# An adaLN attention and mixture block: the long value product in two parts, projections two steps earlier, softmax scale folded into W_Q

## The chip, the cores and the metric

One core of one Trainium2 chip runs one program. The core has five engines that work side by side and meet only at semaphores: TensorE (PE, matrix products), VectorE (DVE), ScalarE (ACT), GpSimd (POOL) and SyncE (SP, which issues the DMA transfers here). The metric is the time of one execution in microseconds (us), as the device measures it; lower is better.

## What is computed

```python
# x: (2, 1024, 256); 16 heads of 128; mod from silu(c) @ wmod; everything float32
h = layernorm(x) * (1 + ca) + sa
q, k, v = h @ W_Q + b_Q, h @ W_K + b_K, h @ W_V + b_V        # per head
scores = q @ k.T / sqrt(128), causal mask, softmax over the row
z = attn @ v;  out = z @ W_O (summed over heads) + b_O
x = x + ga * out
h = layernorm(x) * (1 + cb) + sb
x = x + gb * mixture(h)        # router picks 2 of 8 experts, each x @ Wa[e] @ Wb[e]
```

## The kernel before, in words

Three blocks follow one another, each with a program of its own for every engine: `prepare` (weights and layer norm), `attend` (attention, from about 26 us to 917 us of the execution) and `experts`. A float32 product is made of three matmuls of rounded parts (high by high, high by low, low by high; `product`), so nearly every operand is split: ACT takes a finished bank of PSUM to its high part, DVE subtracts that for the low part.

`attend` goes over 8 **pairs** of heads (`i`); pairs 1 to 6 are one hardware loop (`Fori`) on each engine, pairs 0 and 7 are written out. A pair has 4 **units** (`u`: batch `u // 2`, head `u % 2`), a unit has 8 **steps** (`q`: 128 rows of queries). In step `q` each engine does the following, strictly in the order of its program:

- PE: the scores of the tile two steps on (`score`, 128 rows by up to (q+1)*128 columns, into one of two `s_tile`s, once the exponential that used it is done), and then the **pieces** that a table lists for the step.
- DVE: maximum of the tile two steps on (`maximum`), reciprocal of the row sum of the tile one step on (`invert`), the low parts of the pieces, and the low half of the probabilities of tile `q` (`half_lo`).
- ACT: exponential of the tile one step on, then the high parts of the pieces.
- POOL: the high half of the probabilities of the tile one step on (`half_hi`), the addition of projected output, and three times in a pair the splitting of weights (`split_weights`).
- SP: the transposition of both halves of tile `q` by DMA into `pT`.

The tables are `PIECES_EVEN` for units 0 and 2 and `PIECES_ODD` for units 1 and 3. An entry is (step, kind, number). `proj` 0 to 3 make the query and key of the *next* unit (two halves of 512 rows each), `v` and `wo` are value and output projections, and `z` is the product of probabilities and values: `z` 0 is the first half of this unit's rows, with 4 blocks, and `z` 1 the second half of the unit before, with 8 blocks and twice the rows' history. All pieces but `z` alternate between two banks (`p_bank`), and `bank_free` lets PE begin one only when the piece before it in that bank has been taken out. The takers of `z` come one step later than its making (`late`).

One hand-over matters for what follows. The query and key weights of the next pair are in SBUF early, but they share `w_qkv` with those in use; POOL splits them at step 0 of unit 3, once the last projection of this pair is made, and PE waits for that (`w_split`) ahead of `proj` 0 of unit 3, since that is the first projection of the next pair.

In `maximum` the mask is added to the diagonal block of the score tile and its maximum taken in one custom instruction, the rest of the row is reduced by a second, and a third one combines both and multiplies by -SCALE. The exponential applies SCALE to its input.

## Time and profile before

| | |
|---|---|
| median of 3 runs | 1038.4 us (1038.29 to 1039.34) |
| the profiled execution: its own time, its span | 1038.75 us, 1036.3 us |
| PE busy | 938.3 us (91% of the span), 5441 matmuls |
| DVE busy | 822.2 us (79%) |
| ACT busy | 484.5 us (47%) |
| POOL busy | 533.2 us (51%) |
| mean granted clock of PE | 0.975 of full |
| DMA | 94.79 MB, queue of SP 43.9% of 16 engines |

The rows below come from one profiled execution, whose span leaves out some 2.5 us of the time that is measured around it. Times in rows are us from the span's start. "Idle before" is how long the engine had nothing to do ahead of the instruction, and the name behind it is what ended that.

### The profile page before, as it was taken

The page shows a single profiled execution, that of the slowest core. Times are in us where ns is not written, and L with a number is a line of the kernel's source. Part 1 is how long each engine was busy: PE and PEld are TensorE (multiplying, and loading weights), DVE is VectorE, ACT ScalarE, POOL GpSimd, SP SyncE. Part 2 cuts the span into 40 slices and gives each one's busy share as a digit, 9 for nine tenths or more (in the row PEclk, how much of TensorE's full clock was granted, in tenths as well). Part 3 has the DMA queues.
Part 4 walks back from the last instruction along what each step waited for, and adds up shares of the span by engine and source line. Part 5 has one row for each costly group of instructions (what it writes and reads, how often), then busy time and mean ns, then how long its engine had stood idle before and what let it go on. Part 6 is the DMA issues. An engine that isn't in the chain of part 4 may idle for free. (4 is left out here: it accounts for less than half of the span.)

```text
span 1036.3 us, 20025 instructions
## 1 busy us (share of the span) xinstructions
PE 938.3 (91%) x5441; PEld 742.0 (72%) x5441; DVE 822.2 (79%) x2178; ACT 484.5 (47%) x953; POOL 533.2 (51%) x723
## 2 busy tenths in 40 slices
PE   6889998999999999998999899989998996888997
PEld 5777776776777777776777677767776775667886
DVE  7698887887788778887888688878878889768676
ACT  2465554544454445454554455545544444333432
POOL 2156645564555455554646455645564557345534
PEclk9899999999999999999999999999999998799999
DMA  5255455546444445445444544454447553520001
GB/s 173 58 90 94 89 131 93 92 92 125 96 91 92 89 113 100 87 86 123 97 86 91 126 95 92 85 125 91 92 91 137 124 93 72 90 71 1 22 21 41
DMA packets 322100, 94.79 MB, mean 91 GB/s; under 512 B 312432, under 2 KB 318704, under 8 KB 321904
## 3 DMA queue, kind: packets, MB, share of 16 engines
q1 hardware_dynamic: 322032, 94.08, 43.9%
q8 instruction: 19, 0.31, 0.1%
q14 instruction: 49, 0.40, 0.1%
HBM read 16.42 MB, written 2.10 MB: 18 GB/s over the span
## 5 line engine op out<-in xcount | busy, mean ns | idle before, releaser
L682 POOL TENSOR_SCALAR halves<-probs,inv_sum 128x128 f16<-128x128 f32 (+7 forms) x256 | 216.1, 844 | 401.9 <-issue 237.6
L963 ACT ACTIVATE probs<-s_tile,neg_max 128x128 f32<-128x128 f32 (+7 forms) x256 | 189.3, 739 | 218.3 <-DVE neg_max L1075 217.6
L1120 DVE SCALAR_TENSOR_TENSOR halves<-probs,inv_scaled,halves 128x128 f16<-128x128 f32 (+7 forms) x256 | 245.1, 958 | 8.9 <-POOL inv_scaled L684 8.6
L790 PE MATMUL s_tile<-k_hi,q_hi 128*128 128x512 f32 (+3 forms) x384 | 140.4, 366 | 24.7 <-ACT probs L963 24.2
L1071 DVE TENSOR_REDUCE m_rest<-s_tile 128x1 f32<-128x128 f32 (+6 forms) x224 | 153.1, 683 | 0.0
L790 PE MATMUL z_bank<-pT,v_hi 128*128 128x512 f16 (+3 forms) x384 | 127.1, 331 | 12.2 <-DMA pT<-halves 6.2
L791 PE MATMUL s_tile<-k_lo,q_hi 128*128 128x512 f32 (+3 forms) x384 | 134.6, 351 | 0.0
L792 PE MATMUL s_tile<-k_hi,q_lo 128*128 128x512 f32 (+3 forms) x384 | 133.9, 349 | 0.0
L1068 DVE CUSTOM_DVE_ANT_0 s_tile<-s_tile,mask 128x128 f32<-128x128 f32 x256 | 74.5, 291 | 68.1 <-PE s_tile L792 57.8
L791 PE MATMUL z_bank<-pT,v_hi 128*128 128x512 f16 (+3 forms) x384 | 126.7, 330 | 0.0
L790 PE MATMUL p_bank<-h_hi,w_qkv_hi 128*128 128x512 f32 x256 | 106.3, 415 | 20.1 <-POOL w_qkv_lo L706 10.2
L792 PE MATMUL z_bank<-pT,v_lo 128*128 128x512 f16 (+3 forms) x384 | 123.5, 330 | 0.0
L790 PEld LDWEIGHTS s_tile<-k_hi,q_hi 128*128 128x128 f32 x384 | 73.9, 193 | 44.8 <-ACT probs L963 35.9
L791 PE MATMUL p_bank<-h_lo,w_qkv_hi 128*128 128x512 f32 x256 | 102.1, 399 | 0.0
L792 PE MATMUL p_bank<-h_hi,w_qkv_lo 128*128 128x512 f32 x256 | 101.7, 397 | 0.0
L692 POOL TENSOR_TENSOR acc<-acc,projected 128x512 f32<-128x512 f32 x60 | 93.2, 1553 | 0.0
L684 POOL TENSOR_SCALAR inv_scaled<-inv_sum 128x1 f32<-128x1 f32 x256 | 91.4, 357 | 0.0
L790 PE MATMUL p_bank<-w_o_hi,z_hi 128*128 128x256 f32 x256 | 76.8, 300 | 7.8 <-DVE z_lo L1128 7.6
L791 PEld LDWEIGHTS s_tile<-k_lo,q_hi 128*128 128x128 f32 x384 | 74.2, 193 | 8.5
L792 PEld LDWEIGHTS s_tile<-k_hi,q_lo 128*128 128x128 f32 x384 | 73.7, 192 | 8.3
L972 ACT ACTIVATE q_hi<-p_bank,biases 128x512 fp32r<-128x512 f32 x64 | 44.1, 689 | 75.4 <-issue 56.6
L790 PE MATMUL p_bank<-w_qkv_hi,h_hi 128*128 128x256 f32 x256 | 74.6, 292 | 3.5 <-DVE q_lo L1099 3.0
(227 smaller groups left out, 2161.1 us busy)
## 6 DMA issues: line engine op xcount, KB each, us to landing
pT<-halves SPq DMA_TRANSPOSE x512, 2.6
raw<-in_wqkv SPq DMA_DIRECT2D x7, 768.0 KB, 4.9
raw<-in_wo SPq DMA_DIRECT2D x8, 256.0 KB, 2.8
out<-acc SPq DMA_DIRECT2D x3, 512.0 KB, 3.0
acc<-in_x SPq DMA_DIRECT2D x2, 512.0 KB, 5.1
wm<-in_wmod SPq DMA_DIRECT2D x1, 1024.0 KB, 9.1
acc<-in_x SPq DMA_DIRECT2D x1, 1024.0 KB, 11.4
x_first<-in_x SPq DMA_DIRECT2D x1, 1024.0 KB, 6.8
```

What stands on the lines that cost most here:

```text
L682: pool.tensor_scalar(halves[s][:, 0, 0:q + 1, :], probs[s][:, 0:(q + 1) * P].rearrange("p (k n) -> p k n", n=P), inv_sum[:, s:s + 1], P_SC ...
L684: pool.tensor_scalar(inv_scaled[:, s:s + 1], inv_sum[:, s:s + 1], P_SCALE, None, ALU.mult).then_inc(S["inv_scaled"], 1)
L692: pool.tensor_tensor(dst, dst, projected[k % 2][:, :], ALU.add).then_inc(S["wo_added"], 1)
L790: mm(dst, a[0], b[0], start=start, stop=False)
L791: mm(dst, a[0], b[1], start=False, stop=False)
L792: return mm(dst, a[1], b[0], start=False, stop=stop)
L963: nc.scalar.activation(probs[s][:, 0:w], s_tiles[q % 2][:, 0:w], ACT.Exp, bias=neg_max[:, s:s + 1], scale=SCALE, accum_out=row_sum[:, s:s ...
L972: nc.scalar.activation(dst[0][:, :], bank[:, :], ACT.Identity, bias=bias_of(kind, i, u % 2)).then_inc(S["proj_hi"], 1)
L1068: v.tensor_tensor_reduce(out=diag, in0=diag, in1=mask[:, :], scale=1.0, scalar=-3e38, op0=ALU.add, op1=ALU.max, accum_out=m_diag[:, s:s + ...
L1071: v.tensor_reduce(out=m_rest[:, s:s + 1], in_=t[:, 0:q * P], axis=AX.X, op=ALU.max).then_inc(S["partial_max"], 1)
L1120: v.scalar_tensor_tensor(out=halves[s][:, 1, 0:q + 1, :], in0=probs[s][:, 0:(q + 1) * P].rearrange("p (k n) -> p k n", n=P), scalar=inv_sc ...
```

## The change

Four things change. (1) `z` 1 is made in two parts: the first 4 blocks (`za`) at step 2, the rest (`z`) at step 3, so that a score tile stands between; before, all 8 stood at step 4. Its takers move from step 5 to step 4. (2) `proj` 0 and 1 move from steps 2 and 3 to steps 0 and 1, and `proj` 0 now makes the key and `proj` 1 the query. In odd units `v` 2 moves from step 6 to 3 and `v` 3 from 7 to 6. (3) SCALE is multiplied into W_Q and b_Q: a POOL instruction per pair, in place on the raw weights, ahead of their split, and one in `prepare`, on which the first copy of ACT now waits. (4) DVE adds the mask by a plain addition, does `invert`, and then takes one negated maximum over the whole row.

```diff
-PIECES_EVEN = [(0, "wo", 0), (1, "wo", 1), (2, "proj", 0), (3, "proj", 1), (4, "z", 1), (5, "z", 0),
+PIECES_EVEN = [(0, "wo", 0), (0, "proj", 0), (1, "wo", 1), (1, "proj", 1), (2, "za", 1), (3, "z", 1), (5, "z", 0),
                (6, "wo", 2), (6, "proj", 2), (7, "proj", 3), (7, "wo", 3)]
-PIECES_ODD = [(0, "v", 0), (1, "v", 1), (2, "proj", 0), (3, "proj", 1), (4, "z", 1), (5, "z", 0),
-              (6, "v", 2), (6, "proj", 2), (7, "proj", 3), (7, "v", 3)]
+PIECES_ODD = [(0, "v", 0), (0, "proj", 0), (1, "v", 1), (1, "proj", 1), (2, "za", 1), (3, "z", 1), (3, "v", 2), (5, "z", 0),
+              (6, "proj", 2), (6, "v", 3), (7, "proj", 3)]
...
-PIECES_END = [(2, "h2", 0), (3, "h2", 1), (4, "z", 1), (5, "z", 0), (5, "router", 0),
+PIECES_END = [(2, "h2", 0), (3, "h2", 1), (4, "za", 1), (4, "z", 1), (5, "z", 0), (5, "router", 0),
...
 # prepare, POOL
+                pool.wait_ge(w_in[0], 16)
+                pool.tensor_scalar(raw[:, part(0)], raw[:, part(0)], SCALE, 1.0, ALU.mult, ALU.mult).then_inc(wq_scaled, 1)
 # prepare, ACT
                 for kind in range(3):
                     act.wait_ge(w_in[kind], 16)
+                    if kind == 0:
+                        act.wait_ge(wq_scaled, 1)
...
-            return [(0, 0, q_half[0]), (1, 0, k_first[u % 2]), (1, 1, k_second), (0, 1, q_half[1])][k]
+            return [(1, 0, k_first[u % 2]), (0, 0, q_half[0]), (1, 1, k_second), (0, 1, q_half[1])][k]
 # attend, POOL
                         if (u, q) == (3, 0) and not last:
+                            wait_apart(pool, pool_spare, (S["raw_qkv_in"], 16 * (i + 1)), (S["w_split"], wsplit_to(i, 1)))
+                            pool.tensor_scalar(raw_qkv[:, 0, :], raw_qkv[:, 0, :], SCALE, 1.0, ALU.mult, ALU.mult).then_inc(S["wq_scaled_in"], 1)
+                            wait(pool, S["wq_scaled_in"], i + 1)
                             for kind in range(2):
...
 # attend, DVE
-                    v.tensor_tensor_reduce(out=diag, in0=diag, in1=mask[:, :], scale=1.0, scalar=-3e38, op0=ALU.add,
-                                           op1=ALU.max, accum_out=m_diag[:, s:s + 1]).then_inc(S["partial_max"], 1)
-                    if q:
-                        v.tensor_reduce(out=m_rest[:, s:s + 1], in_=t[:, 0:q * P], axis=AX.X,
-                                        op=ALU.max).then_inc(S["partial_max"], 1)
...
-                    v.tensor_scalar(neg_max[:, s:s + 1], m_diag[:, s:s + 1], other[:, s:s + 1], -SCALE,
-                                    ALU.max, ALU.mult).then_inc(S["max_ready"], 1)
+                def mask_diagonal(i, u, q):
+                    wait_apart(dve, dve_spare, (S["scores"], tiles_to(i, u, q)))
+                    diag = s_tiles[q % 2][:, q * P:(q + 1) * P]
+                    v.tensor_tensor(diag, diag, mask[:, :], ALU.add).then_inc(S["masked"], 1)
...
+                    wait(dve, S["masked"], tiles_to(i, u, q))
+                    v.tensor_reduce(out=neg_max[:, s:s + 1], in_=s_tiles[q % 2][:, 0:(q + 1) * P], axis=AX.X,
+                                    op=ALU.max, negate=True).then_inc(S["max_ready"], 1)
...
                         if ahead:
-                            maximum(*after(i, u, q, AHEAD))
+                            mask_diagonal(*after(i, u, q, AHEAD))
                         if more:
                             invert(*after(i, u, q, 1))
+                        if ahead:
+                            maximum(*after(i, u, q, AHEAD))
```

Where this moves instructions is seen best at the start of unit 3 in the loop. On PE before, the last products of `v` 0 (left operand `w_qkv`, 256 columns) are followed by the score tile 3 and by `v` 1:

```order
L790 MATMUL p_bank<-w_qkv_hi,h_hi 128x256
L791 MATMUL p_bank<-w_qkv_lo,h_hi 128x256
L792 MATMUL p_bank<-w_qkv_hi,h_lo 128x256
L82 REGISTER_ALU
L790 MATMUL s_tile<-k_1_hi,q_hi 128x512 [waits exp_done]
L791 MATMUL s_tile<-k_1_lo,q_hi 128x512
L792 MATMUL s_tile<-k_1_hi,q_lo 128x512
L790 MATMUL p_bank<-w_qkv_hi,h_hi 128x256 [waits wo_out]
```

On PE in the changed kernel, at the same place of the program, `proj` 0 (512 columns) and with it the wait for POOL's split stand right behind `v` 0:

```order
L799 MATMUL p_bank<-w_qkv_hi,h_hi 128x256
L800 MATMUL p_bank<-w_qkv_lo,h_hi 128x256
L801 MATMUL p_bank<-w_qkv_hi,h_lo 128x256
L82 REGISTER_ALU [waits wo_out]
L799 MATMUL p_bank<-h_hi,w_qkv_hi 128x512 [waits w_split]
L800 MATMUL p_bank<-h_lo,w_qkv_hi 128x512
L801 MATMUL p_bank<-h_hi,w_qkv_lo 128x512
```

What moved is the row that waits for `w_split`: it stood 24 rows later, behind score tile 3, `v` 1 and score tile 4. POOL at the same place (`acc` is the sum of projected outputs, `raw` the weights as loaded), before:

```order
L692 TENSOR_TENSOR acc<-acc,projected 128x512 [waits wo_out]
L92 ISA
L704 CAST w_qkv_hi<-raw 128x512 [waits proj_psum,mask_ready]
L706 TENSOR_TENSOR w_qkv_lo<-raw,w_qkv_hi 128x512 [waits w_hi]
L704 CAST w_qkv_hi<-raw 128x512 [waits proj_psum,mask_ready]
L82 REGISTER_ALU
L706 TENSOR_TENSOR w_qkv_lo<-raw,w_qkv_hi 128x512 [waits w_hi]
```

and POOL in the changed kernel:

```order
L698 TENSOR_TENSOR acc<-acc,projected 128x512 [waits wo_out]
L92 ISA
L732 TENSOR_SCALAR raw<-raw 128x512 [waits w_split,raw_qkv_in,mask_ready]
L92 ISA [waits wq_scaled_in]
L710 CAST w_qkv_hi<-raw 128x512 [waits proj_psum,mask_ready]
L712 TENSOR_TENSOR w_qkv_lo<-raw,w_qkv_hi 128x512 [waits w_hi]
```

One instruction came in ahead of the split, and the split did not move. DVE at the head of a step, before (the custom instruction has two rows, L1068):

```order
L92 ISA
L1068 ISA s_tile,m_diag<-s_tile,mask 128x128 [waits scores,mask_ready]
L1068 ISA m_diag 128x1
L1071 TENSOR_REDUCE m_rest<-s_tile 128x1
L82 REGISTER_ALU
L1075 TENSOR_SCALAR neg_max<-m_diag,m_rest 128x1 [waits partial_max]
L1081 RECIPROCAL inv_sum<-row_sum 128x1 [waits exp_done]
```

and DVE in the changed kernel, to the end of that step:

```order
L92 ISA
L1086 TENSOR_TENSOR s_tile<-s_tile,mask 128x128 [waits scores,mask_ready]
L1097 RECIPROCAL inv_sum<-row_sum 128x1 [waits exp_done]
L1091 TENSOR_REDUCE neg_max<-s_tile 128x1 [waits masked]
L82 REGISTER_ALU
```

The reciprocal, which waits for an exponential, now stands ahead of the maximum instead of behind it.

## Rows read from the trace of the kernel before

**Rows 1.** Busy time of a stretch inside the loop: PE, PEld, DVE, ACT, POOL, then clock, DMA share, GB/s

```profile
280.00:400.00 120.00, 112.86 (x649) 87.38 (x648) 96.95 (x260) 58.64 (x119) 66.05 (x92) 0.99 0.47 97
```

**Rows 2.** PE timeline: first score matmul of units 2, 3, 0, 1 and 2

```profile
304.10 0.34 PE L790 MATMUL s_tile<-k_hi,q_hi 128*128 128x384 f32 x1
...
330.06 0.34 PE L790 MATMUL s_tile<-k_hi,q_hi 128*128 128x384 f32 x1
...
357.13 0.34 PE L790 MATMUL s_tile<-k_hi,q_hi 128*128 128x384 f32 x1
...
386.24 0.34 PE L790 MATMUL s_tile<-k_hi,q_hi 128*128 128x384 f32 x1
...
411.54 0.34 PE L790 MATMUL s_tile<-k_hi,q_hi 128*128 128x384 f32 x1
```

**Rows 3.** PE timeline, units 3 to 2: waits, in brackets idle time and its end

```profile
332.50 0.40 PE L790 MATMUL s_tile<-k_hi,q_hi 128*128 128x512 f32 x1
...
337.21 0.50 PE L790 MATMUL p_bank<-h_hi,w_qkv_hi 128*128 128x512 f32 x1 [1.43 <-POOL w_qkv_lo L706]
...
363.88 0.80 PE L790 MATMUL s_tile<-k_hi,q_hi 128*128 128x512 f32 x1 [2.45 <-ACT probs L963]
...
408.61 0.50 PE L790 MATMUL p_bank<-h_hi,w_qkv_hi 128*128 128x512 f32 x1 [0.54 <-DVE v_lo L1105]
...
416.50 0.50 PE L790 MATMUL s_tile<-k_hi,q_hi 128*128 128x512 f32 x1 [0.72 <-ACT probs L963]
```

**Rows 4.** POOL timeline at the start of unit 3

```profile
330.42 0.38 POOL L682 TENSOR_SCALAR halves<-probs,inv_sum 128x128 f16<-128x128 f32 x1 [3.35 <-issue]
...
330.93 2.32 POOL L692 TENSOR_TENSOR acc<-acc,projected 128x512 f32<-128x512 f32 x1
333.20 0.61 POOL L704 CAST w_qkv_hi<-raw 128x512 fp32r<-128x512 f32 x1
...
335.89 1.26 POOL L706 TENSOR_TENSOR w_qkv_lo<-raw,w_qkv_hi 128x512 fp32r<-128x512 f32 x1
```

**Rows 5.** DVE timeline: at the start of unit 3, and behind the loop's edge

```profile
330.11 0.15 DVE L1081 RECIPROCAL inv_sum<-row_sum 128x1 f32<-128x1 f32 x1
...
362.16 0.30 DVE L1068 CUSTOM_DVE_ANT_0 s_tile<-s_tile,mask 128x128 f32<-128x128 f32 x1 [2.10 <-issue]
```

**Rows 6.** Stretches of 2 us behind two stalls of PE (columns as in rows 1); the stall between

```profile
365.00:367.00 2.00, 2.00 (x8) 1.71 (x7) 0.79 (x3) 0.30 (x2) 1.73 (x3) 0.50 0.70 253
...
873.48 0.87 PE L887 MATMUL p_bank<-ident,xn_first 128*128 128x128 f32 x3 [4.92 <-DVE xn_first L1169]
...
878.00:880.00 2.00, 2.00 (x9) 1.53 (x8) 2.00 (x4) 1.45 (x2) 1.55 (x2) 0.69 0.00 0
```

**Rows 7.** Groups of instructions: count, busy us, mean ns of one, idle time before them

```profile
L963 ACT ACTIVATE probs<-s_tile,neg_max 128x128 f32<-128x128 f32 (+7 forms) x256 | 189.3, 739 | 218.3 <-DVE neg_max L1075 217.6
...
L1071 DVE TENSOR_REDUCE m_rest<-s_tile 128x1 f32<-128x128 f32 x32 | 9.1, 285 | 0.0
...
L1075 DVE TENSOR_SCALAR neg_max<-m_diag,m_rest 128x1 f32<-128x1 f32 x224 | 48.0, 214 | 8.0
...
L1619 DVE TENSOR_TENSOR up_lo<-p_bank,up_hi 128x512 fp32r<-128x512 f32 x32 | 21.9, 689 | 27.2 <-ACT up_hi L1428 27.1
...
L682 POOL TENSOR_SCALAR halves<-probs,inv_sum 128x512 f16<-128x512 f32 x32 | 23.5, 734 | 13.9 <-issue 8.7 <-DVE inv_sum L1081 5.2
```

**Rows 8.** Transposing transfers: their number, and median us from issue to landing

```profile
pT<-halves SPq DMA_TRANSPOSE x512, 2.6
```

**Rows 9.** Timelines of ACT, POOL and PE in prepare

```profile
9.61 1.91 ACT L344 ACTIVATE w_qkv_hi<-raw 128x512 fp32r<-128x512 f32 x3 [6.99 <-DMA raw<-in_wqkv]
...
12.95 1.01 POOL L332 TENSOR_TENSOR rstd<-var,power 128x4 f32<-128x4 f32 x1 [5.04 <-DVE var L433]
...
12.19 0.76 PE L385 MATMUL p_bank<-squares,ones_r 128*128 128x256 f32 x2
...
13.55 3.57 PE L367 MATMUL p_bank<-csilu,wm 128*128 128x2 f32 x16 [0.59 <-DMA wm<-in_wmod]
```

More of the change, by code:

```diff
@@ L64, in numbered @@
 def numbered(pieces):
-    others = [p for p in pieces if p[1] != "z"]
-    return [(None if p[1] == "z" else others.index(p), p) for p in pieces]
+    others = [p for p in pieces if p[1] not in ("za", "z")]
+    return [(others.index(p) if p in others else None, p) for p in pieces]
 def pieces_of(first, last, u):
@@ L297, in prepare @@
         ones_ready, wv_squared, bound_in, norm_psum = (sem(n) for n in ("ones_ready", "wv_squared", "bound_in", "first_norm_psum"))
+        wq_scaled = sem("wq_scaled")
         chain = sem("prep_chain")
@@ L463, in _ @@
                 dve.wait_ge(bias_in, 16)
+                v.tensor_scalar(biases[:, 0, :], biases[:, 0, :], SCALE, None, ALU.mult)
                 bound_values(nc, v, link, g, norm_bank[:, 0:2 * DH], 0)
@@ L504, in attend @@
         mask = sbl("mask", [P, P])
-        m_diag, m_rest, neg_max, row_sum, inv_sum, inv_scaled = (
-            sbl(n, [P, SLOTS]) for n in ("m_diag", "m_rest", "neg_max", "row_sum", "inv_sum", "inv_scaled"))
+        neg_max, row_sum, inv_sum, inv_scaled = (
+            sbl(n, [P, SLOTS]) for n in ("neg_max", "row_sum", "inv_sum", "inv_scaled"))
         x_first, xn_first = g["x_first"], g["xn_first"]
@@ L560, in target @@
         def target(i, u, what, k):
-            if what == "z":
+            if what in ("za", "z"):
                 return (i, u) if k == 0 else before_unit(i, u)
@@ L848, in out_project, with attend_part, attend_first @@
                     last.then_inc(S["wo_psum"], 1)
-                def attend_values(bank, i, u, c):
+                def attend_part(bank, i, u, c, part, blocks):
+                    head = u % 2
+                    for k in part:
+                        q0 = max(0, k - HT * c) * P
+                        last = product(bank[:, q0:HALF], cut(vals[u // 2], slice(None), k, slice(head * DH, (head + 1) * DH)),
+                                       [pT[c][:, k, n, q0:HALF] for n in range(2)], k == 0, k == blocks - 1)
+                    return last
+                def attend_first(bank, i, u, c):
                     b, head = divmod(u, 2)
@@ L857, in attend_values @@
                         wait(pe, S["v_lo"], v_to(i, b, 3))
-                    blocks = HT * (c + 1)
-                    for k in range(blocks):
-                        q0 = max(0, k - HT * c) * P
-                        last = product(bank[:, q0:HALF], cut(vals[b], slice(None), k, slice(head * DH, (head + 1) * DH)),
-                                       [pT[c][:, k, n, q0:HALF] for n in range(2)], k == 0, k == blocks - 1)
+                    return attend_part(bank, i, u, c, range(HT), HT * (c + 1))
+                def attend_values(bank, i, u, c):
+                    if c == 0:
+                        last = attend_first(bank, i, u, c)
+                    else:
+                        last = attend_part(bank, i, u, c, range(HT, QT), QT)
                     last.then_inc(S["z_psum"], 1)
@@ L894, in route @@
                     router(nc, logits_in(bank), full[n], square[n], raw_r, ones).then_inc(S["logits_first"], 1)
-                MAKE = {"proj": project, "v": values, "wo": out_project, "z": attend_values, "h1": transpose_h1,
+                MAKE = {"proj": project, "v": values, "wo": out_project, "za": attend_first, "z": attend_values, "h1": transpose_h1,
                         "h2": transpose_h2, "router": route}
@@ L905, in pair @@
                         for n, what, k in pieces:
-                            if what != "z":
+                            if n is not None:
                                 bank_free(pe, i, u, n, first, last)
-                            elif not last and (u, k) == (NORMS_AT[0], 0):
+                            elif not last and (u, what, k) == (NORMS_AT[0], "z", 0):
                                 wait(pe, S["bound_chain"], 4 * i + 1)
@@ L946, in _ @@
                 pair(PAIRS - 1, False, True)
+                attend_first(z_bank[1], PAIRS - 1, UNITS - 1, 1)
                 attend_values(z_bank[1], PAIRS - 1, UNITS - 1, 1)
@@ L1221, in pair @@
                         for n, what, k in pieces:
-                            if what != "wo" or last and u == UNITS - 1:
+                            if what in TAKE and (what != "wo" or last and u == UNITS - 1):
                                 TAKE[what](bank_of(n, k), *target(i, u, what, k), k)
@@ L1239, in _ @@
                 for q in range(AHEAD):
+                    mask_diagonal(0, 0, q)
                     maximum(0, 0, q)
```

14 lines of the change are left out of this document (4 added, 10 removed).

## The prediction, made before the changed kernel ran

> **What bounds the kernel now.** I began with the busy time of a stretch inside the loop. PE is busy for 112.86 of 120 us, at a clock of 0.99; DVE follows with 96.95 [rows 1]. So PE sets the pace. An edit can win at most PE's idle time, and a wait of PE costs its full length. Then I read PE's timeline from the first score matmul of one unit to that of the next, which gives the length of each unit: unit 2 takes 330.06 - 304.10 = 25.96 us, unit 3 27.07, unit 0 29.11, unit 1 25.30 [rows 2]. They hold nearly the same matmuls, so their differences are waits. PE's timeline names them [rows 3]:
>
> - unit 3: 1.43 at `proj` 0, until POOL has split the next weights;
> - unit 0: 2.45 at the score tile of step 2, which needs the exponential of tile 2. DVE was late with its maximum: it sat idle 2.10 with no releaser, just behind the branch of its loop [rows 5]. PE, ACT and POOL show no such hole there;
> - unit 1: 0.54 at `proj` 3, until `v_lo` has emptied the bank;
> - unit 2: 0.72 at the score tile of step 2.
>
> Unit 0 loses more than it waits: behind the stall PE's clock is granted at 0.50 (1.2 of 2.4 GHz) in 365 to 367 us [rows 6]. A unit without waits would take about 25.30 - 0.54 = 24.8. Unit 0 stands 4.3 above that: 2.45 of wait, about 1.4 of slow clock, and small ones. A pair is 107.4 by these lengths, 99.2 without waits.
>
> **The split against the earlier projection.** This is the largest term. POOL's order at the start of unit 3 is: high half of tile 0 (330.42), projected sum (330.93 to 333.25), then the splits of query and key weights, 333.20 to 335.89 + 1.26 = 337.15 [rows 4]. PE starts `proj` 0 at 337.21, that is at once. Before that it had run score tile 2, `v` 0 (done at 332.50), score tile 3, `v` 1 and score tile 4 [rows 2, 3]. In the changed order `proj` 0 stands right behind `v` 0, so in the same clock PE would arrive at 332.50. POOL's end does not come nearer: the split follows `proj` 3 of unit 2, which stays at step 7, and the same projected sum. It moves out by the scaling of W_Q, a one-input instruction over 128x512 for which the nearest row is 734 ns [rows 7]. So PE waits 337.15 + 0.7 - 332.50 = 5.4 instead of 1.43. Bounds: the reciprocal that lets POOL begin is now ahead of its maximum, which may bring POOL forward by up to the 285 and 214 ns of reduction and combination [rows 7]; or DVE arrives later by up to 0.8, since its heaviest steps now lie closer to the end of the unit. So the wait is 4.9 to 6.2, and I keep 5.4. Behind PE stand score tile 3 and all after it; ACT, DVE and SP run dry behind that. Nothing covers it.
>
> A wait of this length also costs clock. The nearest row is the 4.92 stall that ended at 873.48; the clock was still short of full at 0.69 in 878 to 880, some 5 us later, so about 5 us at half speed lose 2.5. Behind the 2.45 stall it was 1.4 [rows 3, 6]. I take 2.0, between them and nearer neither. The Trainium skill ("TensorE: Matmul & The Clock Gate", section "Terms") prices throttled time at its length times (1 - K/N), one half here, and the trace agrees with the 0.50 it shows. The page speaks against this change: it trades short waits for one long one.
>
> Unit 3 then: 27.07 - 1.43 + 5.4 + 2.0, less 0.3 for small waits that a DVE with time to catch up no longer causes = 32.7, so +5.7. The split exists in pairs 0 to 6: 7 x 5.7 = **+40**.
>
> **Steps 0 and 1 filled with projections.** In unit 0 PE brings 3.4 us of work per step in steps 0 and 1 instead of 2 (a score tile, a `wo` and now a `proj`; a `proj` is about 1.45). So it comes to the score tile of step 2 some 2.9 later, and the 2.45 wait for the exponential is gone. But `proj` 1 now wants the bank of `proj` 0, whose low part stands on DVE behind the same loop edge: DVE is past its edge 362.16 - 357.13 = 5.0 into unit 0 [rows 2, 5], perhaps 0.4 later in the new order, plus maximum and low part (1.5), which is 6.9, when PE wants it at 5.5. That leaves a wait of 1.4. It should cost no clock: unit 3, with its 1.43, is only 27.07 - 24.8 = 2.3 above the bare length. Unit 0: 29.11 - 2.45 - 1.4 + 1.4, less 0.6 of small waits = 26.1, so -3.0. The loop goes back five times (into pairs 2 to 6): **-15**; the other two written-out edges have 1 us to gain each: **-2**. Unit 2 loses its 0.72 and about 0.4 more: 8 x -1.1 = **-9**.
>
> **The value product in two parts.** PE's work is the same, 24 matmuls. Its first part needs the second-half tiles of the unit before to have landed 1.8 us earlier in PE's work than now; DVE ends the last of them about 3 us into the unit, landing takes 2.6 [rows 8], and PE comes at about 7.8: hidden, by 2 us. What is new is step 4, which holds a score tile only (1.2 us of PE), while steps 3 to 5 are DVE's long ones (wide maxima, wide halves, `z_lo`: about 2.5 each). In even units my count has DVE just in time. In odd units `v` 2 at step 3 makes DVE wait for PE and ACT ahead of `half_lo(3)`, which delays the landing that `z` 0 needs, and the bank for `proj` 3. I count 1.5 of new waits for unit 1 against the 0.54 removed: 8 x 1.0 = **+8** (bounds 0 and +16). For unit 3 DVE's extra time makes up for it.
>
> **The maximum.** Removed per tile: 214 ns for the combination and the wait for it, and the accumulator read; added: 128 more columns in the reduction, for which 285 ns is the whole of a 128-column one [rows 7]. The mask addition is bounded by the custom instruction it replaces, 0.30 [rows 5], and by nothing. From the start of the mask to the result, 0.21 of combination goes and at most 0.285 of reduction comes, while the reduction must now wait for the mask addition to end: between 0.1 gained and 0.2 lost per tile, or -26 to +50 us over 256 tiles if all of it were on PE's path. PE has two score tiles in flight, which covers it: **0**. In the other direction, the maximum now stands behind a reciprocal that waits for the exponential of the tile before. If that exponential is late, DVE idles; I count up to 0.5 at steps 6 and 7, included in the +8.
>
> By the Trainium skill ("VectorE: DVE Perf Modes", section "The TRN2 errata") a float32 `tensor_tensor` takes (N + 151) / 0.96 ns, an estimate of 291 for N = 128; for 512 columns it gives 691 and the trace has 689 [rows 7]. By it the mask addition costs what the custom instruction did.
>
> **Prepare.** ACT's first copy stood at 9.61; now it waits for POOL's scaling, which follows the second power, done at 12.95 + 1.01 = 13.96, so it comes at 14.7, 5.1 later [rows 7, 9]. The squares of W_V stand behind the copies, and PE's product with them (12.19) moves to 17.3. PE's long chain of small products stands behind it. The idle 0.59 before 13.55 takes up part of the shift: 4.5 if this chain sets the end of `prepare`, 0 if something else does by more. I take **+3**, nearer the chain, since it is long.
>
> **The sum.** +40 - 15 - 2 - 9 + 8 + 0 + 3 = +25 on the span of 1036.3, so 1061; with the 2.45 that lie around it the profiled execution gives 1064, and as the median lay 0.35 below its 1038.75, I say **1063 us**.
>
> **Rivals.** (B) *The stall is absorbed: faster.* The same waits are PE's only loss; if every other one vanished, a pair would be 99.2 + (5.4 - 0.3) + 1.4 = 105.9 against 107.4, or with the wait at its lower bound and the clock held 103.7. That gives -1.5 to -3.7 per pair, some -20, and about 1018. For it speaks that DVE has slack in total (97 of 120). Against it: DVE's work comes in lumps at steps 3 to 6, and the loop edge stays. It decides if the waits left over in a pair besides the split sum to under 1.5; I count 4 or more. (C) *It cancels.* Short clock penalty (1.4), lower bound of the wait, no new waits in odd units: 7 x 4.3 - 26 + 0 = +4, about 1042. (D) *DVE's order becomes the bound.* If the maximum behind the reciprocal costs 0.5 in half of all tiles and this reaches PE, 128 x 0.5 = 64 less what waits overlap, some +20 on the forecast: 1083. For it speaks that ACT waited 217.6 us for this maximum, nearly all of its idle time there [rows 7]. Against it: PE has two tiles in flight. (E) *The clock holds through the stall*, as behind the 1.43 wait: 14 less, 1049; its length speaks against it.
>
> **How the numbers follow.** Forecast (1046 to 1076) 0.60, D 0.12, C 0.14 (half of it within 0.2%, half above), B 0.14. A measurement of this kernel tells about 0.2%, or 2 us, from no change. So slower 0.60 + 0.12 + 0.07 = 0.79, same 0.07, faster 0.14. The range reaches through C and most of D: 1036 to 1086, which leaves out B and some 0.04 above. E lies within the forecast.
>
> **What would show it.** In the profile after: PE waits at the first `h_hi,w_qkv_hi` matmul of unit 3 for POOL `w_qkv_lo`, 4.9 to 6.2 us, 7 times (it is now the largest wait of PE), with clocks of 0.5 behind it; unit 3 is 31 to 34 long and unit 0 about 26. The score wait behind DVE's loop edge has gone, and `proj` 1 waits there instead. ACT's first copy starts at about 14.7. I am wrong if POOL's split ends much earlier relative to PE, or if units 0 to 2 fall to 24.8 each.

## The result and the profile after

The changed kernel takes 1125.3 us (median of 4 runs, 1120.0 to 1126.9) against 1038.9 before: ratio 1.079, 95% interval 1.075 to 1.084. The forecast was 1063, slower by 25; it was slower by 86, and outside the range. The profiled execution has a span of 1122.4 us at a mean clock of 0.954, against 1036.3 at 0.975.

The same stretch as in [rows 1], in the changed kernel (PE, PEld, DVE, ACT, POOL, clock, DMA share, GB/s):

```profile
280.00:400.00 120.00, 104.44 (x581) 81.17 (x582) 83.57 (x169) 52.44 (x106) 52.53 (x82) 0.94 0.45 91
```

Every engine does less in the 120 us, PE 104.44 instead of 112.86. So no engine became the bound: PE waits more. For whom, the list of its waits says (total us, times, longest):

```profile
PE z_bank L799 <- DMA pT<-halves: 50.1, 31, 2.8
PE p_bank L799 <- POOL w_qkv_lo L712: 33.9, 7, 4.9
PE s_tile L799 <- ACT probs L984: 20.6, 30, 2.5
PE p_bank L799 <- DVE k_lo L1115: 16.1, 9, 3.1
```

Before, the first was 6.2 us in 6 times, the second 10.2, the third 24.2, the fourth 0.5. The second was forecast. The first is the surprise: 31 waits in 32 units, for the landing of the transposed halves that `z` 0 reads (landing: the moment at which a transfer's data are all in place).

PE's timeline has the lengths of the units (starts of units 1, 2, 3, 0 and 1, as in [rows 2]):

```profile
302.01 0.34 PE L799 MATMUL s_tile<-k_hi,q_hi 128*128 128x384 f32 x1
...
328.92 0.34 PE L799 MATMUL s_tile<-k_hi,q_hi 128*128 128x384 f32 x1
...
356.45 0.34 PE L799 MATMUL s_tile<-k_hi,q_hi 128*128 128x384 f32 x1
...
390.27 0.34 PE L799 MATMUL s_tile<-k_hi,q_hi 128*128 128x384 f32 x1
...
420.57 0.34 PE L799 MATMUL s_tile<-k_hi,q_hi 128*128 128x384 f32 x1
```

And the waits between them, which answer to [rows 3]:

```profile
322.23 0.39 PE L799 MATMUL z_bank<-pT,v_hi 128*128 128x512 f16 x1 [1.65 <-DMA pT<-halves]
...
348.29 0.38 PE L799 MATMUL z_bank<-pT,v_hi 128*128 128x512 f16 x1 [1.77 <-DMA pT<-halves]
...
363.87 0.79 PE L799 MATMUL p_bank<-h_hi,w_qkv_hi 128*128 128x512 f32 x1 [4.87 <-POOL w_qkv_lo L712]
...
383.59 0.38 PE L799 MATMUL z_bank<-pT,v_hi 128*128 128x512 f16 x1 [1.66 <-DMA pT<-halves]
...
398.90 0.80 PE L799 MATMUL p_bank<-h_hi,w_qkv_hi 128*128 128x512 f32 x1 [2.54 <-DVE k_lo L1115]
...
412.42 0.38 PE L799 MATMUL z_bank<-pT,v_hi 128*128 128x512 f16 x1 [1.54 <-DMA pT<-halves]
```

I added up all units of one kind from their first score matmuls, leaving out the last unit, which ends the loop over pairs. That is the ledger of the loss:

| us | before | after | difference | forecast |
|---|---|---|---|---|
| 8 units 0 | 220.1 | 231.8 | +11.7 | -17 |
| 8 units 1 | 205.2 | 217.7 | +12.5 | +8 |
| 8 units 2 | 206.7 | 217.6 | +10.9 | -9 |
| 7 units 3 | 189.4 | 239.0 | +49.6 | +40 |
| ahead of the first unit | 41.2 | 42.2 | +1.0 | +3 |

They sum to 85.7 of the 86.1 us by which the span grew. Unit 3 was nearly forecast. Of the 61 us missed, 49 lie in units 0 and 2, whose gain never came, 10 in unit 3 and 4 in unit 1; 2 go the other way.

**Why `z` 0 waits.** It needs the low half of tile 3, which DVE makes at step 3, and its transposition. SP's timeline has the transposing instructions of the high and the low half of tile 3 in unit 2, and the view of tile `pT` between 343 and 349 us the time from an instruction's start to its landing:

```profile
344.10 1.19 SPq L652 DMA_TRANSPOSE pT<-halves  x1
...
345.45 1.19 SPq L652 DMA_TRANSPOSE pT<-halves  x1
...
DMA to landing us min/median/max: 2.3/2.5/2.6
```

DVE's timeline over units 1 and 2 (302.01 to 356.45) up to the low half of tile 3 in unit 2:

```profile
314.20 0.30 DVE L1086 TENSOR_TENSOR s_tile<-s_tile,mask 128x128 f32<-128x128 f32 x1 [0.97 <-PE s_tile L801]
...
318.04 0.75 DVE L1121 SCALAR_TENSOR_TENSOR v_lo<-p_bank,v_scale,v_hi 128x512 f16<-128x512 f32 x1 [2.55 <-ACT v_hi L998]
318.70 0.74 DVE L1136 SCALAR_TENSOR_TENSOR halves<-probs,inv_scaled,halves 128x512 f16<-128x512 f32 x1
...
328.73 1.14 DVE L1136 SCALAR_TENSOR_TENSOR halves<-probs,inv_scaled,halves 128x896 f16<-128x896 f32 x1
...
337.24 0.75 DVE L1115 SCALAR_TENSOR_TENSOR q_lo<-p_bank,biases,q_hi 128x512 fp32r<-128x512 f32 x1 [1.56 <-ACT q_hi L993]
...
340.26 0.42 DVE L255 TENSOR_REDUCE size_of<-z_bank 128x1 f32<-128x256 f32 x1 [0.81 <-PE z_bank L890]
...
343.73 0.74 DVE L1136 SCALAR_TENSOR_TENSOR halves<-probs,inv_scaled,halves 128x512 f16<-128x512 f32 x1
```

The same two halves in unit 2 of the kernel before (its start is 304.10), and `z` 0 there on PE:

```profile
301.78 1.14 DVE L1120 SCALAR_TENSOR_TENSOR halves<-probs,inv_scaled,halves 128x896 f16<-128x896 f32 x1
...
317.51 0.94 DVE L1120 SCALAR_TENSOR_TENSOR halves<-probs,inv_scaled,halves 128x512 f16<-128x512 f32 x1
```

```profile
321.46 0.38 PE L790 MATMUL z_bank<-pT,v_hi 128*128 128x512 f16 x1 [0.18 <-issue]
```

In unit 1 DVE waits 0.97 for score tile 5 and then 2.55 for `v` 2, which now stands at step 3 behind the second part of `z` 1; the low half of tile 3 comes after both. In unit 2 DVE is late from the start: the half of tile 6 of the unit before begins 0.19 ahead of the unit, where it began 2.32 ahead. It then waits for what was moved ahead, 1.56 for `proj` 1 and 0.81 for the small product behind the first part of `z` 1. So the low half of tile 3 ends 15.55 into the unit instead of 14.35. PE comes to `z` 0 at 17.6 instead of 17.2, and from the end of the half to `z` 0 it takes 348.29 - 344.47 = 3.8.

Of these, 1.0 is SP's queue: the half is ready at 344.47, while SP transposes the high half until 345.29 and starts on the low one at 345.45. It lands at 347.91, 2.5 behind that start, and PE goes on 0.4 later. So the half of tile 3 is not the only late one in unit 2. SP takes its transpositions in order, and they stand back to back from the low half of tile 2 on, which DVE ended 13.7 into the unit instead of 11.6. The landing moved by these 2.0, more than by the 1.2 of tile 3's own half. Before, the margin was nothing already: the half landed at 321.11, and `z` 0 began at 321.46. In unit 1 SP is not late: its transposition starts 0.08 behind the half, which itself ends 17.4 into the unit instead of 12.5.

### The profile page after: what moved, and what is told of

It is laid out like the page before. It is cut to its first block and busy times, and to the rows that moved or that the text cites. A ratio compares the mean times of both kernels' runs of the same rounds, so it can differ in the third digit from the quotient of the medians.

```text
span 1122.4 us, 19359 instructions
## 1 busy us (share of the span) xinstructions
PE 958.1 (85%) x5441; PEld 761.0 (68%) x5441; DVE 801.8 (71%) x1699; ACT 480.4 (43%) x953; POOL 496.4 (44%) x731
## 3 DMA queue, kind: packets, MB, share of 16 engines
q1 hardware_dynamic: 322032, 94.08, 41.2%
## 5 line engine op out<-in xcount | busy, mean ns | idle before, releaser
L688 POOL TENSOR_SCALAR halves<-probs,inv_sum 128x128 f16<-128x128 f32 (+7 forms) x256 | 191.7, 749 | 521.1 <-issue 360.8
L1136 DVE SCALAR_TENSOR_TENSOR halves<-probs,inv_scaled,halves 128x128 f16<-128x128 f32 (+7 forms) x256 | 227.3, 888 | 0.3
L1091 DVE TENSOR_REDUCE neg_max<-s_tile 128x1 f32<-128x128 f32 (+7 forms) x256 | 193.6, 756 | 11.2 <-issue 11.2
L799 PE MATMUL z_bank<-pT,v_hi 128*128 128x512 f16 (+3 forms) x384 | 127.7, 333 | 51.2 <-DMA pT<-halves 50.1
L799 PE MATMUL s_tile<-k_hi,q_hi 128*128 128x512 f32 (+3 forms) x384 | 144.3, 376 | 20.6 <-ACT probs L984 20.6
L799 PE MATMUL p_bank<-h_hi,w_qkv_hi 128*128 128x512 f32 x256 | 112.7, 440 | 53.3 <-POOL w_qkv_lo L712 33.9
L1115 DVE SCALAR_TENSOR_TENSOR k_lo<-p_bank,biases,k_hi 128x512 fp32r<-128x512 f32 x64 | 48.0, 750 | 93.5 <-ACT k_hi L993 93.5
L1086 DVE TENSOR_TENSOR s_tile<-s_tile,mask 128x128 f32<-128x128 f32 x256 | 75.0, 293 | 46.7 <-PE s_tile L801 45.3
L799 PEld LDWEIGHTS z_bank<-pT,v_hi 128*128 128x128 f16 x384 | 37.8, 98 | 90.5 <-issue 53.5
L799 PEld LDWEIGHTS p_bank<-h_hi,w_qkv_hi 128*128 128x128 f32 x256 | 51.1, 199 | 66.9 <-POOL w_qkv_lo L712 30.4
L998 ACT ACTIVATE v_hi<-p_bank,v_scale 128x512 f16<-128x512 f32 x64 | 44.0, 687 | 107.8 <-issue 75.2
L1121 DVE SCALAR_TENSOR_TENSOR v_lo<-p_bank,v_scale,v_hi 128x512 f16<-128x512 f32 x64 | 47.9, 749 | 56.8 <-ACT v_hi L998 56.8
L993 ACT ACTIVATE k_hi<-p_bank,biases 128x512 fp32r<-128x512 f32 x64 | 44.0, 688 | 90.1 <-PE p_bank L801 85.4
```

Of the source, the lines that this page charges most:

```text
L688: pool.tensor_scalar(halves[s][:, 0, 0:q + 1, :], probs[s][:, 0:(q + 1) * P].rearrange("p (k n) -> p k n", n=P), inv_sum[:, s:s + 1], P_SC ...
L799: mm(dst, a[0], b[0], start=start, stop=False)
L993: nc.scalar.activation(dst[0][:, :], bank[:, :], ACT.Identity, bias=bias_of(kind, i, u % 2)).then_inc(S["proj_hi"], 1)
L998: nc.scalar.activation(vals[b][0][:, 2 * k:2 * k + 2, :].rearrange("p t n -> p (t n)"), bank[:, :], ACT.Copy, scale=v_scale[:, bass.ds(i, ...
L1086: v.tensor_tensor(diag, diag, mask[:, :], ALU.add).then_inc(S["masked"], 1)
L1091: v.tensor_reduce(out=neg_max[:, s:s + 1], in_=s_tiles[q % 2][:, 0:(q + 1) * P], axis=AX.X, op=ALU.max, negate=True).then_inc(S["max_ready ...
```

## The experiments

Ratios are to the kernel before as it was measured beside each run; its median was 1038.9 to 1043.7 us.

**One part alone: the softmax part.** Parts 3 and 4 on the old tables:

```diff
-PIECES_EVEN = [(0, "wo", 0), (0, "proj", 0), (1, "wo", 1), (1, "proj", 1), (2, "za", 1), (3, "z", 1), ...
+PIECES_EVEN = [(0, "wo", 0), (1, "wo", 1), (2, "proj", 0), (3, "proj", 1), (4, "za", 1), (4, "z", 1), ...
```

> The scaled W_Q and the one negated maximum alone (parts 3 and 4 of the change), with the old tables and the whole value product at step 4. Theory A (the losses are PE's: the wait for the weight split and score tiles that come late because of the tables) expects little from this part: the scaling took 1.48 us on POOL in the changed kernel, so PE's wait of 1.43 ahead of the next pair's first projection becomes about 2.9, seven times, +10, and prepare +3; 1045 to 1058. Theory B (the reciprocal ahead of the maximum makes DVE the bound) expects most of the loss here: 1075 or more. Behind the loop's edge DVE should idle 3.5 in two holes, if that comes from the new order of DVE, and 2.1 in one hole, if it comes from the tables.

Measured: 1054.9 us, ratio 1.013 (1.009 to 1.018). Units 1 to 3 of pairs 2 to 6 are no longer than before (24.73, 25.90, 27.00 against 25.31, 25.96, 27.08); unit 0 alone went from 28.07 to 31.68. On DVE there stands, right behind its loop's branch, in place of the one hole of [rows 5]:

```profile
366.37 0.30 DVE L1086 TENSOR_TENSOR s_tile<-s_tile,mask 128x128 f32<-128x128 f32 x1 [1.63 <-issue]
...
369.24 0.56 DVE L1091 TENSOR_REDUCE neg_max<-s_tile 128x1 f32<-128x384 f32 x1 [2.50 <-issue]
```

Two holes with no releaser, 4.1 us instead of 2.1. The time lies within what was expected, but by luck: the split wait is 1.9 a pair and not 2.9, `prepare` costs nothing, and the loss is the edge, +18 us in the units 0.

**One part alone: the value product in two parts**, on the kernel before:

```diff
-... (3, "proj", 1), (4, "z", 1), (5, "z", 0), ...
+... (2, "proj", 0), (2, "za", 1), (3, "proj", 1), (3, "z", 1), (5, "z", 0), ...
```

> The value product in two parts at steps 2 and 3 alone (part 1), all else as before. Theory A: the first part now stands ahead of the score tiles of steps 3 and 4, which come 2.6 later, so the high and low halves of tile 3 come later and the product of step 5 waits for their landing by 1 to 2 us per unit: 32 units, +20 to +45; 1060 to 1085. Theory B expects nothing of it: 1036 to 1042.

Measured: 1065.7 us, ratio 1.023 (1.017 to 1.030). Units 1, 2 and 3 each grew by 0.7 to 1.0, and the landing wait by 20 us:

```profile
PE z_bank L788 <- DMA pT<-halves: 26.7, 22, 3.2
```

All of these stand at `z` 0, and ten more waits there (10.8 us in all, against 5.0 in 2 times before) end with DVE's `z_lo`. What I had called hidden, the landing for the first part of `z` 1, is hidden: PE waits for none there. What fails is `z` 0, for which I had no new wait in even units.

**One part alone: the projections in steps 0 and 1** (with `v` 2 and `v` 3 moved as in the change), `z` 1 whole at step 4, the old softmax:

```diff
-PIECES_EVEN = [(0, "wo", 0), (1, "wo", 1), (2, "proj", 0), (3, "proj", 1), (4, "z", 1), (5, "z", 0), ...
+PIECES_EVEN = [(0, "wo", 0), (0, "proj", 0), (1, "wo", 1), (1, "proj", 1), (4, "za", 1), (4, "z", 1), (5, "z", 0), ...
```

> The projections in steps 0 and 1, key before query, and the value projections moved (part 2) alone, the value product whole at step 4, softmax as before. Theory A: the wait for the weight split is about 4.7 - 0.8 = 4.0 with the slow clock behind it (in the changed kernel 4.87, of which the scaling is at most 1.48), +5 per pair, +35; the score tiles of steps 2 and 3 come later too, which may cost another 1 per unit: 1070 to 1105. Theory B: 1060 at most.

Measured: 1104.7 us, ratio 1.062 (1.057 to 1.066). Unit 3 went to 32.6, unit 0 to 30.0 with no second hole on DVE, and PE waits 31.1 us for the split. The three parts alone lose 1.3, 2.3 and 6.2%, together 9.8; the whole loses 7.9. So they overlap by a fifth.

**The change without the early projections of unit 3** (a table of its own for unit 3):

```diff
-PIECES = [PIECES_EVEN, PIECES_ODD]
+PIECES_THREE = [(0, "v", 0), (1, "v", 1), (2, "proj", 0), (2, "za", 1), (3, "proj", 1), (3, "z", 1), (3, "v", 2), ...
+PIECES = [PIECES_EVEN, PIECES_ODD, PIECES_EVEN, PIECES_THREE]
```

> The changed kernel, but with unit 3's first two projections back at steps 2 and 3, a table of its own for that unit. Unit 3 took 33.8 us and should go to 27 to 29: seven times 5 to 7, so 1125 - 42 = 1083 (1075 to 1092). If the wait for the split were the whole cause, it would be 1045 or less. If the lost time came back as another wait, over 1100.

Measured: 1089.2 us, ratio 1.048 (1.043 to 1.053). Unit 3 fell from 34.3 to 29.4 and the split wait from 33.9 to 13.3 us. 20.6 us less of wait bring 36 us. Most of the rest is clock, as the stretches of 2 us around the stall show (PE busy, granted clock, DMA share, GB/s) in the changed kernel:

```profile
362.00:364.00 2.00, 0.13 (x1) 0.50 0.07 15
364.00:366.00 2.00, 2.00 (x5) 0.50 0.00 0
366.00:368.00 2.00, 2.00 (x7) 0.55 0.00 0
368.00:370.00 2.00, 2.00 (x17) 1.00 0.00 0
```

The clock was at 0.50 (1.2 of 2.4 GHz) when the stall ended at 363.87 and full from 368: about 4 us at half speed, 2.0 lost, as forecast; seven times that is 14, and with 20.6 it makes 35. That this meets 36 is in part luck: by the unit lengths 32.6 us were gained in the units 3 and 6.3 in the units 0, where less of the lower clock stands too (13.7 us instead of 23.9), and 2.4 were lost in the units 1.

**`z` 0 at step 6** instead of step 5, in every unit:

```diff
-... (5, "z", 0), (6, "wo", 2), (6, "proj", 2), (7, "proj", 3), ...
+... (6, "wo", 2), (6, "proj", 2), (6, "z", 0), (7, "proj", 3), ...
```

> The changed kernel with z 0 issued at step 6, behind proj 2, instead of step 5; all else as changed (1125.3 us). Theory A says that the 50 us at z_bank behind the landings are a matter of place: tile 3's halves land 1.7 us after TensorE comes to z 0, and proj 2 (over 2.5 us of work) ahead of it covers that. The landing wait falls from 50 us to under 10 and the time to 1080 to 1100, at most 30 units x 1.7 us = 50 less. Rival L (late chain) says that the landing wait is only where TensorE meets a vector engine that is late by itself: the wait moves to score tiles or to proj 2's and proj 3's followers, and the time stays at 1115 to 1130.

Measured: 1093.8 us, ratio 1.049 (1.041 to 1.056). The landing wait fell from 50.1 to 2.8 us; the waits for an exponential rose from 20.6 to

```profile
PE s_tile L797 <- ACT probs L982: 56.9, 59, 2.5
```

So both theories saw a part: of 47 us, 36 came back as waits at the score tiles, since DVE is the late one. Yet 31 us were gained, 17 of them in the units 3: POOL ended its split there 5.6 into the unit instead of 7.4, and the split wait fell from 33.9 to 25.0 us. So 9 us of the gain, and the clock that goes with them, are the split wait's and not the landing wait's. The units 1 and 2 give 6 and 7.

**`z` 1 one step later**, and with it `v` 2 ahead of both parts:

```diff
-... (1, "proj", 1), (2, "za", 1), (3, "z", 1), (3, "v", 2), (5, "z", 0), ...
+... (1, "proj", 1), (3, "v", 2), (3, "za", 1), (4, "z", 1), (5, "z", 0), ...
```

> The changed kernel with the first part of z 1 at step 3 and the second at step 4, one step later each. Score tile 5 is then issued without the first part (some 2.6 us) ahead of it, the vector engine's half_lo of tile 3, which stands behind the mask of tile 5, comes as much earlier, and z 0 at step 5 finds it landed. Theory A: landing wait from 50 us to under 15, time 1080 to 1095, near the sum of the early projections alone (1.062) and the loop edge. Rival L: the place of z 1 is of no matter once the projections are early, 1115 to 1130.

Measured: 1096.3 us, ratio 1.052 (1.044 to 1.059): 29 us gained, just outside the 1080 to 1095 expected, and a landing wait of 20.5 us in 16 times. The wait went in units 1 and 3 (unit 1 from 26.90 to 25.39), where `v` 2 no longer holds DVE. In unit 2 it stayed at 1.6: score tile 5 came 1.7 earlier there, the low half of tile 3 only 0.2. The expectation that DVE would come as much earlier as the tile was wrong; in unit 2 DVE is late by its own queue, with the projections ahead, and the low half of tile 2, behind which SP's queue stands, came no more than 0.2 earlier either.

**The softmax part in DVE's old order** (mask, maximum, reciprocal).

```diff
                         if ahead:
                             mask_diagonal(*after(i, u, q, AHEAD))
+                            maximum(*after(i, u, q, AHEAD))
                         if more:
                             invert(*after(i, u, q, 1))
-                        if ahead:
-                            maximum(*after(i, u, q, AHEAD))
```

> s1_softmax_only (1054.9 us) with the vector engine's order mask, maximum, reciprocal, as the kernel before has its maximum whole ahead of the reciprocal. Theory E (edge): the loss of 1.3% sits at the loop's edge, where two holes of 1.5 to 2.5 us stand behind the vector engine's branch in place of one of 2.1, whatever the order behind the branch: time 1050 to 1060. Theory O (order): the reciprocal between mask and maximum delays the negated maximum and so the exponential; with the old order the time falls to 1038 or below.

Measured: 1060.0 us, ratio 1.018 (1.011 to 1.025). The order is not the whole loss, but it moves it. The second hole comes with the new order: here DVE has one of 2.1 per edge again, and unit 0 fell to 29.0. In exchange unit 3 rose to 29.0, with the split wait up to 2.4.

**The softmax part with DVE's loop written out.**

```diff
-                with dve.Fori(1, PAIRS - 1) as i:
+                for i in range(1, PAIRS - 1):
                     pair(i, False, False)
```

> s1_softmax_only (1054.9 us) with the vector engine's loop over the six inner pairs written out, so that its program has no branch; the other engines keep theirs. Theory E: both holes behind the branch go, unit 0 falls from 31.5 to about 27, five or six times, and the time from 1054.9 to 1025 to 1035, below the kernel before. Theory O: the branch is innocent, time 1050 to 1058 still. If holes come up elsewhere in straight code, the time stays and they are seen in the vector engine's rows without a releaser.

Measured: 1035.9 us, ratio 0.994 (0.990 to 0.997), 19 us less than with the loop. The holes are gone from DVE, unit 0 is 27.06; unit 3 is 28.1 instead of 27.0. The edge was the whole loss of that part.

**The scaling earlier**, far from the splits:

```diff
-                        if (u, q) == (3, 0) and not last:
+                        if (u, q) == (2, 4) and not last:
                             wait_apart(pool, pool_spare, (S["raw_qkv_in"], 16 * (i + 1)), (S["w_split"], wsplit_to(i, 1)))
                             pool.tensor_scalar(raw_qkv[:, 0, :], ...).then_inc(S["wq_scaled_in"], 1)
+                        if (u, q) == (3, 0) and not last:
```

> The changed kernel with the scaling of the key-side input (the 128x512 multiplication of 1.48 us on GpSimd) at step 4 of unit 2 instead of in front of the two splits at the start of unit 3. Theory A: the wait at w_qkv_lo in unit 3 falls from 4.9 us by 1.48 + 0.27 us to 3.1, seven times, and the clock may stay up in more of them: 1125 falls to 1105 to 1115. Rival P: GpSimd waits for its data (projections 2 and 3 of unit 2 must have read the old weights) and not for its own work, so the wait stays near 4.9 and the time within 5 us of 1125.

(What is scaled is the query weight; the expectation's "key-side" is a slip.) Measured: 1116.0 us, ratio 1.071 (1.067 to 1.074), 9 us less, where 10 to 20 were expected. The split wait fell from 4.87 to 4.0, half of the way to 3.1. Where the other half went is seen on POOL, first in the changed kernel and then in this one:

```profile
356.86 1.28 POOL L698 TENSOR_TENSOR acc<-acc,projected 128x512 f32<-128x512 f32 x1
358.22 1.48 POOL L732 TENSOR_SCALAR raw<-raw 128x512 f32<-128x512 f32 x1
359.97 0.61 POOL L710 CAST w_qkv_hi<-raw 128x512 fp32r<-128x512 f32 x1 [0.27 <-POOL raw L732]
```

```profile
580.23 0.62 POOL L732 TENSOR_SCALAR raw<-raw 128x512 f32<-128x512 f32 x1
...
592.48 1.28 POOL L698 TENSOR_TENSOR acc<-acc,projected 128x512 f32<-128x512 f32 x1
593.71 1.60 POOL L710 CAST w_qkv_hi<-raw 128x512 fp32r<-128x512 f32 x1
```

The scaling takes 0.62 in quiet and 1.48 here; when it is gone, the cast behind takes 1.60 instead of 0.61. The 0.9 belong to the place. DVE's widest half stands beside it:

```profile
357.16 2.06 DVE L1136 SCALAR_TENSOR_TENSOR halves<-probs,inv_scaled,halves 128x1024 f16<-128x1024 f32 x1
```

Elsewhere the same instruction takes 1.28 (the row at 392.45 further on). DVE's starts during POOL's addition and lasts 0.8 longer; POOL's next starts as the addition ends and lasts 0.9 longer: as if each had waited for the one that began first. In [rows 4] it was the addition that took 2.32: DVE's wide half had begun 0.1 ahead of it, at 330.83, and took 1.27. The Trainium skill ("SBUF — State Buffer", section "Who interferes with whom") states that a VectorE instruction with two SBUF inputs contends with a GpSimd instruction that reads SBUF, by an exclusive lock, and that the order of issue decides who waits. The trace agrees: whichever began first, the addition at 356.86 or the half at 330.83, took no longer than the 1.28 it takes elsewhere.

**The kernel before with DVE's loop written out.**

> The kernel before with the vector engine's inner loop written out, the other engines' loops as they are. Theory E: its single hole of 2.1 us behind the branch (10.1 us in 5 times) goes and unit 0 gets shorter by 1.5 to 2.5 us, five times: 1026 to 1032. If it gains as much as the softmax part did (19 us, 1020 or below), the softmax part brings nothing of its own; if it gains nothing (1037 to 1040), the loop's edge costs only where there are two holes, and s8_softmax_unrolled's lead is the softmax part's.

Measured: 1037.1 us, ratio 0.995 (0.994 to 0.997). The hole of 2.1 goes, but unit 0 only falls from 28.07 to 27.68: a landing wait of 2.0 at `z` 0 takes its place. As long as that wait stands behind it, removing the edge is worth little. Whose wait it is, DVE's, SP's and PE's rows of unit 0 (its start is 357.19) tell:

```profile
368.85 0.94 DVE L1120 SCALAR_TENSOR_TENSOR halves<-probs,inv_scaled,halves 128x512 f16<-128x512 f32 x1
...
372.95 1.19 SPq L646 DMA_TRANSPOSE pT<-halves  x1
...
375.69 0.38 PE L790 MATMUL z_bank<-pT,v_hi 128*128 128x512 f16 x1 [1.99 <-DMA pT<-halves]
```

DVE's low half of tile 3 is ready at 369.79, and its transposition starts 3.2 later. SP had issued the loads of the next weights at 362.11 and 362.78, and since 363.44 it works off transpositions back to back, one every 1.36 us; this is the eighth. So here the late engine is SP.

**The softmax part, loop written out, scaling early.**

> s8_softmax_unrolled (1035.9 us median, span 1031.1) with the scaling moved to step 4 of unit 2 as in s9. Theory A: the split wait of unit 3 falls from 1.93 to 0.2 to 0.5 us, seven times, with less of the lower clock behind it: 1020 to 1028. Rival P: the wait stays at 1.9 and the time within 3 us of s8.

Measured: 1025.0 us, ratio 0.984 (0.981 to 0.986), 12 us under s10, the kernel before with its loop written out. The split wait fell to 0.98 a pair (expected 0.2 to 0.5, again because of the lock), unit 3 to 25.99.

**The whole change, DVE's loop written out.**

> The changed kernel (1125.3 us) with the vector engine's inner loop written out. Theory E: the two holes behind the branch (1.5 + 2.0 us) go, proj 1 of unit 0 finds its bank free, unit 0 falls from 30.3 to about 27, five or six times: 1100 to 1112. If the edge is hidden behind the later score tiles, the time stays at 1120 to 1127.

Measured: 1121.8 us, ratio 1.078 (1.075 to 1.082): 3.5 less, not 13 to 25. The wait for `k_lo` in unit 0 is gone (16.1 to 1.5 us), and the landing wait of the same unit rose to 3.0, that of all units to 62.7 us. SP's queue is what is left there: the half of tile 3 is ready some 14.2 into unit 0, its transposition starts at 16.6. Removing one late step behind which another stands shows nothing. That left open whether the causes add up.

**Both table causes away:** s4's table for unit 3 and `z` 0 at step 6 everywhere.

> The changed kernel with both causes in the piece tables taken away: unit 3's projections 0 and 1 back at steps 2 and 3 (as s4, 1089.2 us, 36 less) and z 0 at step 6 in every unit (as s5, 1093.8 us, 31 less). Theory A (two separate causes in TensorE's order): the two add up, 1125 - 36 - 31 = 1058, range 1052 to 1066. Rival: both relieve the same late chain and overlap, 1075 to 1089.

Measured: 1056.3 us, ratio 1.016 (1.011 to 1.021). 1125.3 - 36 - 31 = 1058: the two add up, although both relieve the split wait (now 3.2 us in all).

**All four away:** s13 with the loop written out and the scaling early.

> s13_late_z0 with the vector engine's inner loop written out and the scaling at step 4 of unit 2. If the four named causes (split wait, landing of tile 3, the holes at the loop's edge, scaling in front of the splits) are the whole of the 86 us, this stands at the kernel before or below it: s13's time less 10 to 20 us for the edge, less 0 to 6 for the scaling, that is 1035 to 1048. If it stays over 1055, part of the loss has another cause.

Measured: 1026.5 us, ratio 0.988 (0.983 to 0.992), mean clock 0.985. This is more than expected: 30 us for the edge and the scaling, where they brought 3.5 and 9 alone; 21 of the 30 lie in the units 0, 5 in the units 3. All units are alike, 25.7 to 26.3. Between the first unit and 855 us PE has no wait over 1.5 us left, none for POOL, and next to none for a landing:

```profile
PE s_tile L800 <- ACT probs L985: 55.5, 60, 2.5
...
PE z_bank L800 <- DMA pT<-halves: 2.7, 3, 1.4
```

The 55.5 us of waits lie in 60 short pieces (the one of 2.5 at the very end of `attend`), and the granted clock does not fall once before 855 us. The whole loss is accounted for: s14 has the rest of the change, the early projections of units 0 to 2 and the divided product, and stands 1.5 us from s11, which has neither. What it does not show is a gain of these parts.

**Two attempts at better:** `z` 0 of unit 0 alone at step 6, on s11 and on s10:

```diff
-... (5, "z", 0), (6, "wo", 2), (6, "proj", 2), ...
+... (6, "wo", 2), (6, "z", 0), (6, "proj", 2), ...
```

> s11_softmax_unrolled_early (1025.0 us) with z 0 of unit 0 alone at step 6, between wo 2 and proj 2. Its landing wait there, 2.0 us in each of eight pairs, is covered by wo 2 if tile 3's halves only land late: 1008 to 1015. If the vector engine is what is late in unit 0, the wait moves to a score tile or a bank: 1020 to 1026.

> The control of s15 without the softmax part: the kernel before with the vector engine's loop written out (s10, 1037.1 us) and z 0 of unit 0 at step 6. Its landing wait is 2.0 us per pair as well: 1020 to 1028, so that the softmax part's own gain is what s15 has under it, 8 to 14 us. If both come out equal the softmax part gains nothing by itself.

Measured: 1030.5 us, ratio 0.990 (0.986 to 0.993), and 1038.1, ratio 0.998 (0.996 to 1.000). Both miss what was expected. Neither gains, and s15 is 5.5 us longer than s11. The 2.0 us stay, only at the next bank: in s15 PE waits 17.2 us in 10 times, up to 2.0, for `z_lo` at a `p_bank`. What delays unit 0's tile 3 is SP's queue, as the rows at s10 show (in s15 too its transposition starts 15.8 into the unit). That the two loads put SP behind fits, but no run took them away. The best version remains s11, with s14 within its error.

## Why the prediction was wrong

- **The split wait** (5.4, bounds 4.9 to 6.2) measured 4.87, at its lower bound, and its clock 2.0, as forecast. PE arrived 2.55 into unit 3 (forecast 2.44), POOL ended at 7.37 (forecast 7.8). The scaling was mis-sized, 1.48 + 0.27 for 0.7, but the addition ahead of it took 1.28 instead of 2.32, one lock moved from one instruction to the next, and POOL began it 0.46 earlier. That the two cancel is luck.
- **The failed step: "In even units my count has DVE just in time."** No new wait at `z` 0 was in the sum for them. DVE was taken to follow PE, while it enters unit 2 2.1 later and waits for `proj` 1; the count had no term for SP's queue, which adds up to 1.0 (2.2 once) between the half and its transposition in even units; and the kernel before already had a margin of nothing. Measured: 0.5 to 2.9 of wait at `z` 0 in even units as well, mostly 1.2 to 1.8, and 50.1 us in all. s2 shows the value product's share alone (`z` 0's landing wait from 6.2 to 26.7 us). s5 takes the wait away everywhere and s6 in the odd units, though a part of what s5 gains is the split wait's.
- **Odd units** were forecast by the right cause (`v` 2 at step 3) and at +8 for unit 1; measured +12.5, within the bound of +16.
- **Units 0 and 2: -26 forecast, +22.6 measured.** The waits at the score tile of step 2 (2.45 and 0.72) did leave that place, and others came for them at `z` 0 and, in unit 2, 0.71 at a later score tile: DVE is the late engine, and PE's new order gave it no time. In unit 0 the wait for `proj` 1's bank was 2.54, not 1.4, because DVE's edge has a second hole of 2.0 that no row before showed:

```profile
392.45 1.28 DVE L1136 SCALAR_TENSOR_TENSOR halves<-probs,inv_scaled,halves 128x1024 f16<-128x1024 f32 x1
395.25 0.30 DVE L1086 TENSOR_TENSOR s_tile<-s_tile,mask 128x128 f32<-128x128 f32 x1 [1.52 <-PE s_tile L801]
...
397.63 0.56 DVE L1091 TENSOR_REDUCE neg_max<-s_tile 128x1 f32<-128x384 f32 x1 [2.02 <-issue]
```

  The premise that this wait costs no clock failed with it: the units 0 have 23.9 us of the lower clock instead of 17.1.
- **The maximum at 0** was right inside a pair (s1's units 1 to 3), wrong at the edge (+18 us in s1). Rival D, DVE's order as the bound of all units, falls with s1, whose units 1 to 3 are no longer than before, and with s7.
- **Prepare**: ACT's first copy came at 14.84 (forecast 14.7) and PE's product at 17.18 (17.3), yet the first unit started only 1.0 later: that chain does not set the end.
- **Two sums of rivals** are off, without weight for the result: B's 99.2 + 5.1 + 1.4 is 105.7, not 105.9, and C's unit 3 comes to +4.6 by its own terms, not +4.3, so 1044 instead of 1042.
- **The side** was right for the reason given, the long split wait. The size was wrong because new waits at `z` 0 and, in unit 0, at the edge stand where units 0 and 2 were to gain.

## What to carry to other kernels

When work moves forward on one engine, follow what is queued behind its takers on the others, to the last consumer, with the queues between in it (here 2.5 us from the transposition's start to its landing, and up to 3.2 until SP starts it); an operand that arrives just as it is wanted has no slack, though the profile shows no wait for it. Price a wait by its length plus clock: 20.6 us taken from seven long stalls brought 33 in their units (s4). And undo causes together before calling one harmless: the loop's edge was worth 3.5 us alone in this kernel, 19 in the softmax part, and with the scaling 30 once the tables were mended.
